# Self-attention value products: four heads in four column groups, with the reciprocal row sums applied at the gate

## The diff under test

One value product for four heads, the reciprocals beside it.

The four heads that one step of the group index g holds now write the four column groups of one chunk, and their products are issued together, once in four steps. The probabilities are transposed and multiplied as they leave the exponential. The reciprocal sums of four heads are formed by one instruction, widened to 32 columns for each head, transposed into the other half of the same PSUM bank, and multiplied with the gate; the gate takes two instructions for each group and is spread over the round. The bias of the values is added when they are copied to SBUF, which moves from ScalarE to VectorE. Weights and biases of the gate and of the output projection are laid out in the new order at the start.

```diff
-    PROB_RING, PT_RING = 6, 4
+    PROB_RING, PT_RING = 6, 2 * EC
...
-            act.dma_start(wo[:], w_out_t.rearrange("(m p) n -> p m n", p=P)).then_inc(in_weights, 16)
+            for m in range(EC):
+                rows_m = slice(DH_A * m, DH_A * (m + 1))
+                act.dma_start(bp_by_place[rows_m, :, :], cols[:, 12:16].rearrange("(g d) n -> d g n", d=DH_A)).then_inc(in_weights, 16)
+                act.dma_start(wo[rows_m, :, :], w_out_t[P * m:P * (m + 1), :].rearrange("(g d) n -> d g n", d=DH_A)).then_inc(in_weights, 16)
...
-            def take_v(b):
-                act.wait_ge(av_done.sem, av_done.at(b - 1, HEADS))
-                for f in (VP, VP + 1):
-                    filled(b - 1, f)
-                    taken(nc.scalar.copy(v_a[:, f - VP, :], proj[f % 2][:, :]), f)
...
-            def gate(b):
-
-                dve.wait_ge(av_done.sem, av_done.at(b - 1, HEADS))
-                for m in range(EC):
-                    ins = dve.scalar_tensor_tensor(out=gated_t[:, m, :], in0=av[m // 2][:, (m % 2) * S:(m % 2 + 1) * S],
-                                                   scalar=bv[:, m:m + 1], in1=silu_p[:, m, :], op0=ALU.add, op1=ALU.mult)
-                    if m % 2 == 1:
-                        ins.then_inc(gated.sem, 1)
+            def gate(b, g):
+
+                if g == 0:
+                    filled(b, WO + 1)
+                dve.wait_ge(gated.sem, gated.at(b, g))
+                dve.wait_ge(av_done.sem, av_done.at(b, g + 1))
+                dve.tensor_tensor(scaled_silu[:], av[g % 2][:, S:2 * S], silu_p[:, g, :], ALU.mult).then_inc(gate_scaled.sem, 1)
+                dve.wait_ge(gate_scaled.sem, gate_scaled.at(b, g + 1))
+                dve.tensor_tensor(gated_t[:, g, :], av[g % 2][:, 0:S], scaled_silu[:], ALU.mult).then_inc(gated.sem, 1)
+
+            def last_gate(b):
+                gate(b - 1, HPC - 1)
+
+            def take_v(b):
+                dve.wait_ge(av_done.sem, av_done.at(b - 1, HPC))
+                for f in (VP, VP + 1):
+                    filled(b - 1, f)
+                    taken(dve.tensor_tensor(v_a[:, f - VP, :], proj[f % 2][:, :], bv_row[:], ALU.add), f)
...
-            def one_over_sum(b, u):
-                dve.wait_ge(exp_ready.sem, exp_ready.at(b, u + 1))
-                dve.reciprocal(rden[:, u, :], den[:, u, :]).then_inc(rden_ready.sem, 1)
-
-            def probabilities(b, u):
-                dve.wait_ge(rden_ready.sem, rden_ready.at(b, u + 1))
-                slot = prob[:, u % PROB_RING, :]
-                for c in range(TC):
-                    s = slot[:, 0:P] if c == 0 else slot[:, P:P + S]
-                    ins = dve.tensor_scalar(s, s, rden[:, u, c:c + 1], None, ALU.mult)
-                ins.then_inc(prob_ready.sem, 1)
+            def one_over_sums(b, g):
+
+                dve.wait_ge(exp_ready.sem, exp_ready.at(b, EC * (g + 1)))
+                dve.reciprocal(rden[:], den[:, EC * g:EC * (g + 1), :]).then_inc(rden_known.sem, 1)
+
+            def widen(b, g):
+
+                dve.wait_ge(rden_known.sem, rden_known.at(b, g + 1))
+                dve.wait_ge(av_done.sem, av_done.at(b, g))
+                dve.tensor_copy(rden_wide[:], rden[:].rearrange("p m c -> p c m").unsqueeze(3).broadcast_to([P, TC, EC, DH_A])).then_inc(rden_ready.sem, 1)
...
-            steps = {1: [gate], 2: [low_x, silu], 3: [forget_gates], 7: [out_stats], 8: [residual_sum, lambda b: take_k(b, 0)], 9: [residual_stats],
-                     10: [lambda b: take_k(b, 1)], 11: [lambda b: half_p(b, 0)], 12: [x1_of], 13: [lambda b: half_p(b, 1)],
-                     14: [lambda b: x_stats(b + 1)], 16: [lambda b: x_normalised(b + 1)]}
+            steps = {0: [take_v], 1: [last_gate], 2: [low_x, silu], 3: [forget_gates], 7: [out_stats], 8: [residual_sum, lambda b: take_k(b, 0)], 9: [residual_stats, lambda b: gate(b, 0)],
+                     10: [lambda b: take_k(b, 1)], 11: [lambda b: half_p(b, 0)], 12: [x1_of], 13: [lambda b: half_p(b, 1), lambda b: gate(b, 1)],
+                     14: [lambda b: x_stats(b + 1)], 16: [lambda b: x_normalised(b + 1)], 17: [lambda b: gate(b, 2)]}
...
             def transposes(b, u):
                 pe.wait_ge(pt_taken[u % 2].sem, pt_taken[u % 2].at(b, u // 2))
-                pe.wait_ge(prob_ready.sem, prob_ready.at(b, u + 1))
+                pe.wait_ge(exp_ready.sem, exp_ready.at(b, u + 1))
...
-            def values(b, u):
-                g, m = divmod(u, EC)
-                h = HPC * m + g
-                if u == 0:
+            def values(b, g):
+
+                if g == 0:
                     in_sbuf(b - 1, VP)
                     in_sbuf(b - 1, VP + 1)
-                if u in (0, 2):
-                    pe.wait_ge(gated.sem, gated.at(b, u // 2 + 1))
-                pe.wait_ge(pt_taken[u % 2].sem, pt_taken[u % 2].at(b, u // 2 + 1))
-                o = av[m // 2][DH_A * g:DH_A * (g + 1), (m % 2) * S:(m % 2 + 1) * S]
-                dims = slice(DH_A * h, DH_A * (h + 1))
-                matmul(o, v_a[:, 0, dims], pt[:, u % PT_RING, 0:S], start=True, stop=False)
-                matmul(o[:, P:S], v_a[:, 1, dims], pt[:, u % PT_RING, S:S + P], start=False, stop=True).then_inc(av_done.sem, 1)
+                pe.wait_ge(gated.sem, gated.at(b, g - 1))
+                pe.wait_ge(rden_ready.sem, rden_ready.at(b, g + 1))
+                for c in range(TC):
+                    transpose(av[g % 2][:, S + c * P:S + (c + 1) * P], rden_wide[:, c, :, :].rearrange("p m d -> p (m d)"), ident[:])
+                for k in range(2):
+                    pe.wait_ge(pt_taken[k].sem, pt_taken[k].at(b, 2 * g + 2))
+                for c in range(TC):
+                    keys = slice(c * S, c * S + S - c * P)
+                    for m in range(EC):
+                        h, u = HPC * m + g, EC * g + m
+                        ins = matmul(av[g % 2][DH_A * m:DH_A * (m + 1), c * P:S],
+                                     v_a[:, c, DH_A * h:DH_A * (h + 1)], pt[:, u % PT_RING, keys], start=(c == 0), stop=(c == TC - 1))
+                ins.then_inc(av_done.sem, 1)
...
-                    if i >= 4:
-                        values(b, i - 4)
+                    if i >= EC + 3 and (i - EC - 3) % EC == 0:
+                        values(b, (i - EC - 3) // EC)
```

More of the change, by code:

```diff
@@ L86, in keep @@
             return stack.enter_context(nc.sbuf_tensor(name, shape, dt))
+        passed = {e: sem(f"passed_{e}") for e in ("pool", "dve", "sp")}
         ident = keep("ident", [P, P])
@@ L106, in decoder_layer, with self_phase @@
             row = half("row", [P, 2 * D + E])
-            self_phase(nc, sem, sig, x, w_in_t, w_out_t, wq, wkv, wout, wr, cols, rows, heads_rows, y_bias, x1_dram,
-                       list_dram, ident, wq_s, wkv_s, wox, wr_s, col, row)
-            cross_phase(nc, sem, sig, ctx_in, mask, x1_dram, x2_dram, list_dram, ident, vx, pt, wq_s, wkv_s, wox, wr_s, col,
+            self_phase(nc, sem, passed, sig, x, w_in_t, w_out_t, wq, wkv, wout, wr, cols, rows, heads_rows, y_bias, x1_dram,
+                       list_dram, ident, wq_s, wkv_s, wox, wr_s, col, row, pt[:, KC * INNER // N_KEYS:, :])
+            cross_phase(nc, sem, passed, sig, ctx_in, mask, x1_dram, x2_dram, list_dram, ident, vx, pt, wq_s, wkv_s, wox, wr_s, col,
                         row, gates, counts)
-        expert_phase(nc, sem, w1, b1, w2, b2, x2_dram, list_dram, out, ident, gates, counts)
-def self_phase(nc, sem, sig, x, w_in_t, w_out_t, wq, wkv, wout, wr, cols, rows, heads_rows, y_bias, x1_dram, list_dram,
-               ident, wq_s, wkv_s, wox, wr_s, col, row):
+        expert_phase(nc, sem, passed, w1, b1, w2, b2, x2_dram, list_dram, out, ident, gates, counts)
+def self_phase(nc, sem, passed, sig, x, w_in_t, w_out_t, wq, wkv, wout, wr, cols, rows, heads_rows, y_bias, x1_dram, list_dram,
+               ident, wq_s, wkv_s, wox, wr_s, col, row, spare):
     FILLS = 12
@@ L138, in self_phase @@
         by = sb("by", [HEADS, 1])
-        inw, inb, bq, bk, bp = (col[:, a:z] for a, z in ((0, 2), (2, 4), (4, 8), (8, 12), (12, 16)))
-        bv, onw, onb = col[:, 24:28], row[:, 0:256], row[:, 256:512]
+        inw, inb, bq, bk = (col[:, a:z] for a, z in ((0, 2), (2, 4), (4, 8), (8, 12)))
+        onw, onb = row[:, 0:256], row[:, 256:512]
+        bp_by_place, bp, bv = sb("bp_by_place", [P, HPC, EC]), sb("bp", [P, HPC]), col[:, 24:28]
         smear = sb("smear", [P, EC])
@@ L150, in self_phase @@
         no_token = sb("no_token", [P, JUNK // P, ENTRY], I32)
-        zeros = sb("zeros", [P, 512])
         own_rows = sb("own_rows", [P, HPC, EC])
@@ L178, in self_phase @@
         p_half = sb("p_half", [P, EC, S])
-        silu_p = sb("silu_p", [P, EC, S])
-        gated_t = sb("gated_t", [P, EC, S])
+        silu_p, gated_t = (spare[:, 2 * n:2 * n + 2, :].rearrange("p (m h) (i s) -> p (m h i) s", h=2, i=2) for n in range(2))
         prob = sb("prob", [P, PROB_RING, 3 * P])
@@ L183, in self_phase @@
         den = sb("den", [P, HEADS, TC])
```

(113 more changed lines are left out.)

## The computation

```python
proj = layer_norm(x) @ W_in.T + b_in
q, k, v, p, y = split(proj)                  # v: 16 heads of 32; p: 512 gate inputs
scores = q @ k.T / (s * s * sqrt(32)) + mask # causal, with relative positions from y
attn = softmax(scores)                       # exp(score - max) / sum of the row
o = attn @ v                                 # [b, head, 256, 32] -> [b, 256, 512]
out = layer_norm((silu(p) * o) @ W_out.T)
x = layernorm(x + out)
```

## Baseline

| what | value |
|---|---|
| time, median of 3 runs | 2831.76 us (2828.37 to 2832.1) |
| profiled execution, its own time | 2831.48 us |
| span of the profile | 2829.7 us |
| busy: TensorE (PE) | 2572.1 us, 91% |
| busy: VectorE (DVE) | 1984.8 us, 70% |
| busy: ScalarE (ACT) | 1759.8 us, 62% |
| busy: GpSimd (POOL) | 809.3 us, 29% |
| granted TensorE clock, mean | 0.96 |

### Its profile

The page is one execution under the profiler, slowest core; times in us unless marked ns, Lnnn a source line. Parts: engine busy times, 40 slices in busy tenths (PEclk is TensorE's granted clock), DMA queues, the critical chain, the costliest instruction groups (busy, mean ns, idle before and its releaser), DMA issues. The chain is left out here.

```text
span 2829.7 us, 62032 instructions
## 1 busy us (share of the span) xinstructions
PE 2572.1 (91%) x17978; PEld 2068.6 (73%) x17978; DVE 1984.8 (70%) x5918; ACT 1759.8 (62%) x4386; POOL 809.3 (29%) x853
## 2 busy tenths in 40 slices
PE   5999999999869999999999999999999559999990
PEld 3666766667557777777777777777777459999990
DVE  4777777777647766667766677666677358888867
ACT  4777777777536666566666566665666246667650
POOL 1212212122143222332223332233332224444422
PEclk9999999999979999999999999999999779999995
DMA  5534344343410000000000000000000067767746
GB/s 170 122 89 111 85 104 111 92 111 85 97 31 10 15 16 16 9 8 15 16 16 16 8 9 15 16 16 9 8 15 16 12 193 235 235 235 234 240 156 226
DMA packets 161791, 228.13 MB, mean 81 GB/s; under 512 B 33920, under 2 KB 128512, under 8 KB 161152
## 3 DMA queue, kind: packets, MB, share of 16 engines
q1 hardware_dynamic: 151248, 205.85, 25.8%
q0 software_dynamic: 9664, 20.53, 2.0%
q10 hardware_dynamic: 752, 0.53, 0.1%
HBM read 140.70 MB, written 23.74 MB: 58 GB/s over the span
## 5 line engine op out<-in xcount | busy, mean ns | idle before, releaser
L1370 DVE CUSTOM_DVE_ANT_0 x_prob<-x_score,x_mask_add 128x512 f32<-128x512 f32 x512 | 348.0, 682 | 274.9 <-PE x_score L1594 216.6
L1180 ACT ACTIVATE x_prob<-x_prob,x_low 128x512 f32<-128x512 f32 x512 | 366.6, 719 | 212.8 <-DVE x_low L1370 210.1
L1186 ACT COPY x_pt<-x_ptb 128x512 f32<-128x512 f32 x512 | 272.9, 584 | 240.3 <-PE x_ptb L1606 237.9
L1107 POOL TENSOR_TENSOR x_k_lo<-x_whole,x_k_hi 128x512 fp32r<-128x512 f32 x136 | 174.6, 1284 | 442.8 <-ACT x_k_hi L1226 440.4
L416 ACT ACTIVATE prob<-prob,low 128x128 f32<-128x128 f32 (+1 forms) x512 | 230.0, 454 | 101.7 <-DVE low L644 101.7
L1381 DVE TENSOR_SCALAR x_prob<-x_prob,x_rden 128x512 f32<-128x512 f32 x512 | 281.5, 591 | 0.6
L1606 PE MATMUL x_ptb<-ident,x_prob 128*128 128x128 f32 x2048 | 266.2, 273 | 0.0
L1623 PE MATMUL x_av<-x_pt,x_vx 128*64 128x256 f32 x2048 | 249.3, 385 | 0.0
L1606 PEld LDWEIGHTS x_ptb<-ident,x_prob 128*128 128x128 f32 x2048 | 230.3, 141 | 7.9 <-issue 5.8
L1350 DVE COPY x_whole<-x_proj 128x512 f32<-128x512 f32 x204 | 138.8, 686 | 128.7 <-PE x_proj L1527 126.6
L1988 ACT ACTIVATE h_t<-h_bank,b_s 128x256 f32<-128x256 f32 x312 | 130.8, 470 | 124.6 <-PE h_bank L2207 116.3
(11 more groups left out here) (257 smaller groups left out, 7672.2 us busy)
## 6 DMA issues: line engine op xcount, KB each, us to landing
w_s<-w SPq DMA_DIRECT2D x156, 512.0 KB, 5.6
q_parts<-q_hi SPq DMA_DIRECT2D x136, 128.0 KB, 2.4
k_parts<-k_hi SPq DMA_DIRECT2D x136, 128.0 KB, 2.4
q_parts<-q_lo SPq DMA_DIRECT2D x68, 128.0 KB, 2.4
k_parts<-pos_parts SPq DMA_DIRECT2D x136, 64.0 KB, 2.4
k_parts<-k_lo SPq DMA_DIRECT2D x68, 128.0 KB, 2.4
w_s<-expert_rows SPq DMA_DIRECT2D x16, 512.0 KB, 4.4
b_s<-b SPq DMA_DIRECT2D x39, 128.0 KB
```

Of the source, the lines that this page charges most:

```text
L1107: pool.tensor_tensor(part_of(n, q_lo, k_lo), whole_of(n), part_of(n, q_hi, k_hi).bitcast(F32), ALU.subtract).then_inc(low_ready.sem, 1)
L1180: nc.scalar.activation(slot, slot, ACT.Exp, bias=low[:, u:u + 1], scale=-1.0, accum_out=den[:, u:u + 1]).then_inc(exp_ready.sem, 1)
L1186: nc.scalar.copy(pt[:, u % PX_RING, :], ptb[u % 2][:, :]).then_inc(pt_taken[u % 2].sem, 1)
L1370: dve.tensor_tensor_reduce(prob[:, u % PROB_RING, :], score[u % 2][:, :], mask_add[:, :], -X_SCALE, 3.0e38, ALU.add, ALU.min, low[:, u:u + ...
```

## Forecast, written ahead of the run

TensorE was taken to bound the self-attention loop until ScalarE catches up; a group saves 1.3 to 2.0 us, a sequence 5 to 8, counted as 5.8, and 16 x 5.8 = 93 us gives 2738 us, range 2690 to 2790.

## Timing with the edit

Faster: a run takes 1.4% less time than it did.

The changed kernel takes 2791.43 us, the median of four runs (2787.72 to 2794.18), beside 2831.14 us for the kernel before: a ratio of 0.9862, with a 95% interval of 0.985 to 0.9874. It is 40 us faster, where 93 us were forecast, and lies just above the range. The way was right, the size less than half.

A forecast was written before the change was run, and what follows sets the result against it.

The forecast's parts named there:

- The value products: Self-attention, four heads: 3.1 us before; 1.5 us if four column groups overlap no better than two, about 0.75 if fully.
- the two transposes that were added: Extra TensorE work for each group of four heads in the self-attention, forecast to cost 0.16 us.
- The step that failed: Self-attention loop: TensorE bounds, and work leaving its queue shortens a sequence until ScalarE, about 32.7 us, catches up.
- VectorE and ScalarE off the path: Self-attention loop: VectorE loses the probabilities' multiplication and gains less work, ScalarE loses the values' copy; no size given.
- What would be given back: Round's end: TensorE waits for ScalarE's copies, and longer idle times can lower the granted clock; no separate size given.
- the gain came from VectorE's lost work alone: Rival from the experiments: without scaling, the kernel before would take about 2791 us; no chance given.

## Review

### Why the prediction was right in its way and wrong in its size

**The main cause.** The kernel went from 2831.14 to 2791.43 us, 40 us less, where the prediction counted 93. Four column groups working at once take 8.3 us of work off TensorE in each of 16 rounds (a round is one sequence), but its waits for ScalarE and VectorE grew by 5.9 us, from 2.4 to 8.3 us of a round; of the 133 us only 2.4 us a round, 39 us, are left. The two sides were measured apart: with the changed kernel's order of work (four heads in one burst, the scaling at the gate, the copy of the values on VectorE) but all four heads in one column group, the kernel took 2908.32 us, 78 us more than before the change, and TensorE waited 6.7 us of a round. The four column groups brought it from there to 2791.43 us, 117 us less. So 4.3 of the 5.9 us of new waits came with the order of the work, and the other 1.6 us came when TensorE had less to do between them.

**The value products were priced rightly.** The prediction read from the cross-attention that instructions in two column groups take half as long, and put the saving for four heads at 1.3 us if four groups do no better, 2.0 us if they overlap fully. It was the upper end: 0.79 us for the products and 0.31 us for the two transposes that were added, in place of 3.1 us. In one column group the same sixteen instructions took 2.72 us, so four groups are 3.4 times as fast. The Trainium skill, TensorEngine Tiling (Array Packing), section Theoretical Speedup, gives a speedup of up to 4 times where the small dimension is 32 or less, here the 32 columns of a head's values; the 3.4 times measured here agree with it.

**The step that failed** is "TensorE bounds the stage, and what leaves its queue shortens it until ScalarE, at about 32.7 us a sequence, catches up". It took the busy time of the second engine as the next limit, and put VectorE and ScalarE off the path. But the round stopped shrinking at 42 us, with ScalarE busy only 31.7 us of it and TensorE 33.7. What would be given back, waits at the round's end and a lower clock, was named but had no row to size it: of a saving of 5 to 8 us a sequence the prediction counted 5.8, so it gave back 2.2 us at the most. TensorE's work fell by the upper end, 8.3 us, and 5.9 us of it came back as waits. About 4 us of these are waits for the tanh, for k and q and for a row's extremum, which fall inside the round and not at its end.

**Where the waits come from.** As the timelines are read here, three of four steps have lost their value product, so TensorE reaches the next projection before a PSUM bank is free for it. Scores, mask, exponential, copy and the emptying of the bank form a chain through three queues, each of which works in order. In one place of the trace a projection waited 1.74 us for a tanh on ScalarE, which stood behind exponentials, which had waited 0.63 us for a mask on VectorE, which stood behind two gate products. Which queue is full changes every few microseconds within a round. Therefore no single relief helped much: leaving out 3.8 us a round of TensorE's projection work changed nothing (2793.81 us; the round at full clock lost 0.8 us, and a lower granted clock took that back), the copies of q and casts of k left out of ScalarE's work gave 15 us (2776.08 us), and the halved gate inputs and the product of reciprocals and gate left out of VectorE's gave 8 us (2783.05 us); the last two together gave 39 us (2752.23 us). That the chain itself is the limit is argued from these; moving the gate products behind the mask, or giving the projections a further bank, was not tried. The Trainium skill, TensorEngine Tiling (Array Packing), section PSUM Bottleneck, says that tiling speeds up TensorE but not the evacuation of PSUM, which may become the bottleneck. Here that holds in part: TensorE waited for banks to be emptied, those of the projections above all, but neither ScalarE (31.7 us of a round of 42) nor VectorE (28.8 us) was full on average.

**What moved to VectorE.** The trace of the changed kernel also shows the copy of the values, now 1.3 us of VectorE's time at the head of a round, ahead of the mask of the second head. ScalarE waits 1.45 us for that mask, and only behind its exponentials comes the copy of the transposed input (start, duration):

```profile
435.55 1.29 DVE L659 TENSOR_TENSOR v_a<-proj,bv_row 128x512 f32<-128x512 f32 x2 [0.59 <-PE av L849]
...
437.42 0.40 ACT L431 ACTIVATE prob<-prob,low 128x128 f32<-128x128 f32 x1 [1.45 <-DVE low L675]
...
438.31 1.00 ACT L442 ACTIVATE xn_t<-proj,col 128x256 f32<-128x256 f32 x2
```

TensorE's wait for the transposed input grew from 1.3 to 2.1 us a round. That the move of this copy is the cause of those 0.8 us is read from the order of the queues and was not tried alone, nor was how much of the 4.3 us that the new order costs belongs to the burst, the place of the gates, or this copy.

**The rivals.** That the gain came from VectorE's lost work alone falls: the kernel before without the reciprocals and their multiplication took 2823.23 us, 7 us less, and the kernel with the four heads in one column group has VectorE's relief too and was slower than before. The clock isn't the reason for the missing gain either: a round at a granted clock of 1.00 took 43.42 us before and 41.12 us after, a difference of 2.3 us, and the mean rounds differ by 2.4.

### What to carry to other kernels

When work leaves the busiest engine, the next limit need not be the busy time of the second engine; here the round stopped about 10 us above it, at a chain through the in-order queues of three engines. So read stretch by stretch which engine is full, and price the new waits there. Small products that are spread over the steps may also cover the latency of the other engines; gathered into a burst they cost less, but leave gaps in the steps that lost them. To learn what such a regrouping costs by itself, run it with its benefit switched off; here that split a gain of 39 us into a gain of 117 and a loss of 78.

### What the runs showed of the hardware

Four column groups overlap almost fully even for f32 products whose two instructions follow each other in the same group: sixteen instructions took 0.79 us in four groups and 2.72 us in one, 3.4 times as long, and their weight loads, 0.59 us in the same trace, fitted into the 0.79.

A lower granted clock of TensorE can take a saving back. With a third of the projections' partial products left out, a round took 40.32 us at a granted clock of 1.00, but 42.30 us at 0.92. In that run the starts of long instructions went from 0.23 to 0.43 us apart right after TensorE had stood idle for 2.04 us, and the granted clock from 1.00 (2.4 GHz) to 0.53, close to the lower level of 1.2 GHz; a round's value between is the mean over such stretches.
